# Routing edges with the fields as weights and slot one-hots as the moving side, made once per group of 32 columns

## The chip, the cores and the metric

One core of one Trainium2 chip runs the whole program in one launch. The metric is the device time of an execution in microseconds; the text calls the engines PE (TensorE, matmuls), PEld (its weight loads), DVE (VectorE), ACT (ScalarE), POOL (GpSimd) and SP (the queue that issues DMAs).

## The reference

A graph of 3125 nodes (64 features each) and 100,000 edges, sorted by destination node. Each edge has a source, a destination, a type (one of 500) and 64 attributes. Two networks run one after the other, each followed by an addition to its input and a layer norm:

```
deg, inv_deg = edges per destination, 1 / max(deg, 1)
nbr_r = segment_sum(edge_attr, dst) * inv_deg
layer(h, W, b) = relu(concat[h, segment_sum(h[src], dst) * inv_deg, nbr_r] @ W + b)      # network 0, two layers
scores = leaky_relu(s_h[src] + s_t[dst] + s_r[edge_type])                                 # network 1, two layers
w = segment_softmax(scores, src)
Z = segment_sum(0.85 * w * Z[dst], src) + 0.15 * h          # three times, two heads
ent = Z @ W_o + x
```

All of it rests on knowing, for each pair of node tiles (a source tile and a destination tile, 25 x 25 of 128 nodes), which edges run between them.

## The kernel before, in words

The kernel works on 25 tiles of 128 nodes (`NT`). Early on it loads the edges into SBUF as columns: 98 blocks (`EB`) of 8 columns (`BE`) with 128 edges each, one edge a partition. Because the edges are sorted by destination, those of destination tile t lie within a window of six blocks, 48 columns (`WIN`), that begins at block 4t.

The stage that the change rewrites is the second `with` block after the edge load (L407 to L597). It puts each edge of destination tile t into a slot of the block (source tile, t): 256 slots (`CAP`) for each of 25 source tiles, three small numbers (fields) for each. The result is `placed`, and from it later stages build all one-hot matrices. The steps for a tile t:

- `mark(t)` on DVE: `bucket` (L477) is one-hot over 27 source tiles for each of the 48 columns, `upto` (L480) its running sum, and `sent` (L485, three instructions) the fields at each edge's source tile, three fields by 25 source tiles, laid out [field, source tile, column] in bf16. The columns of one field number are 48 bf16 apart, so 96 bytes.
- `rank_edges(t)` on PE (L531, L532): six matmuls of 432 columns turn the running sums into each edge's rank in its bucket, in `psRank`.
- `place(t)` on DVE: `chosen` (L493) and `rank` (L497) pick each edge's own rank; then L503, 48 instructions, writes a one-hot over 256 slots for each column into `slot` [column, slot].
- `route(t)` on PE (L545): for each of 48 columns and each half of the slots, one matmul with 128 slots of `slot` as weights and the 75 field columns of `sent` moving, 96 in all, summed in `psFields`. In the trace's names the moving operand stands first: psFields<-sent,slot. ACT copies the result to `placed` (L592).

The same loop sums the edge attributes by node: ACT and POOL split the attributes into two halves (L585, L453), DVE's `mark_nodes` (L510) makes a one-hot over 96 nodes in fp32r, and `sum_attr` (L567) multiplies them, 32 matmuls a tile, into `psNodes`; ACT copies its banks to `attr_T` (L589).

The order of the work is written out by hand, engine by engine, and semaphores join the engines. DVE's loop is `mark(t + 1)`, `place(t)`, `mark_nodes` of t's four blocks; PE's is `rank_edges(t + 1)`, `route(t)`, `sum_attr` of the four blocks. `slot`, `sent`, `bucket` and `psFields` have two buffers. The wait for `routed` in `mark(t)` keeps `sent` of tile t from being written before route(t - 2) has ended:

```
if t >= 2:
    dve.wait_ge(routed, t - 1)
```

## Time and profile before

| | |
|---|---|
| median of 3 runs | 5640.13 us (5638.41 to 5643.79) |
| the profiled execution | 5639.7 us |
| its span, first to last instruction | 5637.9 us |
| PE, DVE, ACT, POOL busy | 3833.7, 4746.5, 2938.0, 458.7 us |
| the stage of this change | about 100 to 836 us |
| mean granted clock of TensorE over the span | 0.76 |

The page gives one execution: busy time of each engine, the span in 40 slices, the DMA queues, and the costliest groups of instructions by line. A matmul's duration runs from its start to the modelled end of its results, so in a stream of matmuls the distance between two starts is less than one's duration; the timeline merges such a stream into one row with its length and count, and length over count is the distance. Busy time is the time that some instruction of the group covers.

### The profile page before, as it was taken

The numbers are of one execution on the slowest core, as the hardware profiler recorded it, in microseconds if no ns is written. First come the engines' busy times: TensorE is split into PE (matmuls) and PEld (weight loads), VectorE is DVE, ScalarE is ACT, GpSimd is POOL, SyncE is SP. The second block draws the span as 40 slices with busy tenths as digits, with TensorE's granted clock in tenths as the row PEclk, the third lists the DMA queues.
The fourth block names the chain that finished last, engine by engine and source line by source line (L and its number), as shares of the span: only waits on it lengthen the run. The fifth ranks groups of instructions, "written<-read, shape, count | busy, mean of one in ns | idle before, by whom it ended". The sixth has DMA issues, their size and how long they took to land. (4 is left out here: it accounts for less than half of the span.)

```text
span 5637.9 us, 134673 instructions
## 1 busy us (share of the span) xinstructions
PE 3833.7 (68%) x51178; PEld 3380.7 (60%) x51179; DVE 4746.5 (84%) x6245; ACT 2938.0 (52%) x4397; POOL 458.7 (8%) x265
## 2 busy tenths in 40 slices
PE   2999996777794222268889899732221786997995
PEld 1777776666453111157779899711211775997994
DVE  4888876899313899999999999739999998999995
ACT  0111110677301455568868778515554786886883
POOL 0111110000000232200000000003232000000000
PEclk9755555788885555589989999855555998999997
DMA  1111107555740323323233233112322332332330
GB/s 39 38 38 38 38 12 269 203 219 222 259 148 0 111 105 110 110 94 109 89 106 110 76 123 110 58 40 97 114 105 82 123 110 82 111 110 88 111 116 29
DMA packets 118938, 585.31 MB, mean 104 GB/s; under 512 B 21746, under 2 KB 22770, under 8 KB 115564
## 3 DMA queue, kind: packets, MB, share of 16 engines
q1 hardware_dynamic: 104364, 501.02, 25.2%
q10 hardware_dynamic: 14400, 81.93, 3.6%
q8 instruction: 115, 1.88, 0.1%
q14 instruction: 59, 0.48, 0.0%
HBM read 479.37 MB, written 103.53 MB: 103 GB/s over the span
## 5 line engine op out<-in xcount | busy, mean ns | idle before, releaser
L2003 PE MATMUL f_l_spread_gps<-f__parts,f_l_spread_ot 128*128 128x128 bf16 (+1 forms) x22500 | 1195.9, 212 | 170.4 <-DMA f_l_spread_ot<-onehots 137.2
L2063 ACT ACTIVATE f_l_spread_halves<-f_l_spread_gw 128x1280 fp32r<-128x1280 f32 (+1 forms) x750 | 957.9, 1277 | 552.1 <-PE f_l_spread_aps L2014 331.2
L2003 PEld LDWEIGHTS f_l_spread_gps<-f__parts,f_l_spread_ot 128*128 128x128 fp8e4 x22500 | 1088.8, 99 | 235.5 <-DMA f_l_spread_ot<-onehots 138.2
L2014 PE MATMUL f_l_spread_aps<-f_l_spread_halves,f_l_spread_wide 128*128 128x256 f32 (+1 forms) x7500 | 1073.8, 290 | 117.1 <-DVE f_l_spread_halves L2037 116.2
L2032 DVE TENSOR_TENSOR f_l_spread_gw<-f_l_spread_gps,f__w_edge 128x1280 f32<-128x1280 f32 x750 | 1115.0, 1487 | 40.6 <-PE f_l_spread_gps L2003 39.9
L2037 DVE TENSOR_TENSOR f_l_spread_halves<-f_l_spread_gw,f_l_spread_halves 128x1280 fp32r<-128x1280 f32 (+1 forms) x750 | 1117.8, 1490 | 1.6 <-ACT f_l_spread_halves L2063 1.5
L2014 PEld LDWEIGHTS f_l_spread_aps<-f_l_spread_halves,f_l_spread_wide 128*128 128x128 f32 x7500 | 941.1, 189 | 142.3 <-issue 135.2
L2056 ACT ACTIVATE f_l_spread_wide<-f_l_spread_ot 128x1280 fp32r<-128x1280 fp8e4 x750 | 943.0, 1257 | 0.0
L2278 ACT ACTIVATE f_l_prod_a<-f_l_ot,f_l_shifted 128x128 bf16<-128x128 fp8e4 x2000 | 588.7, 386 | 287.4 <-DVE f_l_shifted L2187 287.4
L2294 POOL TENSOR_TENSOR f_l_prod_p<-f_l_ot,f_l_shifted 128x1024 bf16<-128x1024 fp8e4 x150 | 324.9, 2191 | 3151.1 <-DVE f_l_shifted L2187 3151.1
L545 PE MATMUL psFields<-sent,slot 128*128 128x75 bf16 x2400 | 452.2, 382 | 26.8 <-DVE slot L503 26.8
L1937 ACT ACTIVATE f_out<-f_psT 128x1024 fp8e4<-128x1024 f32 (+1 forms) x350 | 306.8, 943 | 251.6 <-PE f_psT L1911 165.2
L545 PEld LDWEIGHTS psFields<-sent,slot 128*128 128x128 bf16 x2400 | 334.4, 140 | 151.4 <-issue 43.0
L1883 DVE TENSOR_TENSOR f_out<-iotab,f_lows 128x1024 fp8e4<-128x1024 bf16 (+1 forms) x350 | 365.7, 1106 | 6.2 <-DVE f_lows L1877 4.3
L1911 PE MATMUL f_psT<-ident,f_out 128*128 128x128 fp8e4 x2500 | 217.8, 242 | 131.6 <-ACT f_out L1937 122.5
L592 ACT ACTIVATE placed<-psFields 128x75 bf16<-128x75 f32 x50 | 21.7, 630 | 533.0 <-PE psFields L545 533.0
L2148 PE MATMUL f_l_turn<-identb,f_l_merge 128*128 128x128 bf16 x100 | 18.8, 292 | 385.9 <-DVE f_l_merge L2222 385.9
L503 DVE TENSOR_SCALAR slot<-iota,rank 128x256 bf16<-128x256 bf16 x1200 | 280.4, 313 | 0.0
L1911 PEld LDWEIGHTS f_psT<-ident,f_out 128*128 128x128 fp8e4 x2500 | 172.0, 109 | 160.2 <-issue 142.3
L2148 PEld LDWEIGHTS f_l_turn<-identb,f_l_merge 128*128 128x128 bf16 x100 | 6.8, 104 | 388.9 <-issue 332.2
L2141 PE MATMUL f_l_pick<-f_l_stab,f_l_ot 128*128 128x6 bf16 x2500 | 73.8, 167 | 231.5 <-DMA f_l_ot<-onehots 231.5
L2141 PEld LDWEIGHTS f_l_pick<-f_l_stab,f_l_ot 128*128 128x128 fp8e4 x2500 | 70.8, 104 | 234.5 <-issue 214.6
(252 smaller groups left out, 4576.4 us busy)
## 6 DMA issues: line engine op xcount, KB each, us to landing
f_l_spread_ot<-onehots SPq DMA_DIRECT2D x300, 800.0 KB, 4.3
f_l_ot<-onehots SPq DMA_DIRECT2D x150, 800.0 KB, 5.9
onehots<-f_out ACTq DMA_DIRECT2D x100, 800.0 KB
f_ids<-f_id_dram SPq DMA_DIRECT2D x25, 1600.0 KB, 8.1
f_near_count<-edge_counts SPq DMA_DIRECT2D x50, 800.0 KB, 4.3
attr<-in_edge_attr SPq DMA_DIRECT2D x24, 1024.0 KB, 5.4
edge_counts<-f_count SPq DMA_DIRECT2D x25, 800.0 KB, 5.6
x<-in_x SPq DMA_DIRECT2D x1, 768.0 KB
```

The lines of the kernel that those rows point to most:

```text
L545: last = nc.tensor.matmul(psF[:, n, h * 3 * NT:(h + 1) * 3 * NT], slot[:, n, c, h * T:(h + 1) * T], sent[:, n, :, :, c].rearrange("p k s - ...
L1883: last = nc.vector.tensor_tensor(out8[:, n, 2 + k, 8 * i * T:(8 * i + m) * T].rearrange("p (c e) -> p c e", e=T), iotab[:, :].unsqueeze(1) ...
L1911: last = nc.tensor.matmul(psT[:, k, c * T:(c + 1) * T], out8[:, n, 2 + k, o:o + T], ident8[:, :], start=True, stop=True, skip_group_check= ...
L1937: nc.scalar.activation(out8[:, n, k, 8 * i * T:(8 * i + m) * T], psT[:, k, 0:m * T], ACT.Copy, saturate=False).then_inc(copied, 1)
L2003: last = nc.tensor.matmul(gps[:, (NS * n + i) % 2, j, 0:F], ot[:, n, 0, c * T:(c + 1) * T], table[:, c // BCH, part, :], start=(part == 0) ...
L2014: last = nc.tensor.matmul(aps[:, n, 0:2 * GW], wide[:, (NS * n + i) % 2, j, :], halves[:, (NS * n + i) % 2, j, :, :].rearrange("p k w -> p ...
L2032: nc.vector.tensor_tensor(heads, g, w.unsqueeze(3).to_broadcast([T, SU, H, D]), ALU.mult).then_inc(weighted, 1)
L2037: nc.vector.tensor_tensor(halves[:, b, :, 1, :], gw[:, i, :, :], halves[:, b, :, 0, :].bitcast(F32), ALU.subtract).then_inc(low, 1)
L2056: nc.scalar.activation(wide[:, b, :, :].rearrange("p c e -> p (c e)"), ot[:, n, 1, SU * i * T:SU * (i + 1) * T], ACT.Copy).then_inc(widene ...
L2063: nc.scalar.activation(halves[:, b, :, 0, :], gw[:, i, :, :], ACT.Copy).then_inc(high, 1)
L2278: last = nc.scalar.activation(prod_a[:, a, j, h, :], ot[:, n, 1, c * T:(c + 1) * T], ACT.Copy, scale=shifted[:, n, c, h:h + 1])
L2294: nc.gpsimd.tensor_tensor(prod_p[:, a, :, :, :], *factors(n, k), ALU.mult).then_inc(made_p, 1)
```

## The change

`route` swaps its operands. The 75 field columns of `sent` are now the weights, and the one-hots of all 256 slots are moving, so one matmul of 256 columns stands where two of 75 stood, and `psFields` holds fields by slots. Windows of neighbouring tiles overlap by 16 columns. The one-hots are therefore made for groups of 32 columns, each once (`place(g)`), from `group_rank`, which adds the ranks that an edge has in either window; group g serves tile g with all its columns and tile g + 1 with its last 16, which is tile g + 1's first third. `slot` is laid out [slot, column], so the 256 values of one column are 32 bf16 apart (64 bytes), and is made by two `tensor_tensor` instructions of 4096 elements in the place of 48 `tensor_scalar` of 256. `places`, `lanes` and `nodes96` are constants spread out ahead of the loop. Since `psFields` now has fields as rows, ACT copies it to `by_row`, PE turns it with two transposes (`turn`) into `psTurned`, and ACT copies that to `placed` (`keep`).

Along with it: `bucket` compares bf16 `tile_key` (made for each tile) with bf16 `lanes`; `chosen` is written [column, source tile], so its reduction reads runs, while `chosen` itself reads `psRank` and `bucket` in turned order; `mark_nodes` writes bf16 `nodes_b` and ACT widens that to fp32r `nodes`; `sent` has three buffers, `psNodes` two banks for three.

```diff
-                    dve.wait_ge(iotas, 3)
-                    nc.vector.tensor_copy(iota256[:, :], iotaf[:, :]).then_inc(consts, 1)
-                    dve.wait_ge(consts, 4)
+                    dve.wait_ge(iotas, 1)
+                    nc.vector.tensor_copy(lanes[:, :, :], lanef[:, 0:NB].unsqueeze(2).to_broadcast([T, NB, WIN])).then_inc(consts, 1)
+                    nc.vector.tensor_copy(nodes96[:, :, :], lanef[:, 0:NW].unsqueeze(2).to_broadcast([T, NW, BE])).then_inc(consts, 1)
+                    nc.vector.tensor_copy(places[:, :, :], lanef[:, :].unsqueeze(2).to_broadcast([T, CAP, GCOL])).then_inc(consts, 1)
+                    dve.wait_ge(consts, 6)
...
                     def mark(t):
                         n = t % 2
...
+                        nc.vector.tensor_scalar(tile_key[:, n, :], key[:, cols, :].rearrange("p b j -> p (b j)"), float(32 * t), None,
+                                                ALU.subtract).then_inc(keyed, 1)
...
+                        dve.wait_ge(keyed, t + 1)
+                        nc.vector.tensor_tensor(bucket[:, n, :, :], tile_key[:, n, :].unsqueeze(1).to_broadcast([T, NB, WIN]),
+                                                lanes[:, :, :], ALU.is_equal).then_inc(marked, 1)
...
-                        if t >= 2:
-                            dve.wait_ge(routed, t - 1)
+                        if t >= 3:
+                            dve.wait_ge(routed, t - 2)
                         for k in range(3):
-                            last = nc.vector.tensor_tensor(sent[:, n, k, :, :], bucket[:, n, 0:NT, :],
+                            last = nc.vector.tensor_tensor(sent[:, t % 3, k, :, :], bucket[:, n, 0:NT, :],
...
-                    def place(t):
+                    def pick(t):
...
+                        if t >= 1:
+                            dve.wait_ge(rank_set, t)
+                        nc.vector.tensor_tensor(chosen[:, :, :].rearrange("p c (g s) -> p c g s", g=3),
+                                                psR[:, :, 0:NB // 3 * WIN].rearrange("p g (s c) -> p c g s", c=WIN),
+                                                bucket[:, n, :, :].rearrange("p (g s) c -> p c g s", g=3), ALU.mult).then_inc(picked, 1)
...
-                        nc.vector.tensor_reduce(rank[:, n, :], chosen[:, :, :].rearrange("p s c -> p c s"), AX.X, ALU.add).then_inc(rank_set, 1)
-                        if t >= 2:
-                            dve.wait_ge(routed, t - 1)
+                        nc.vector.tensor_reduce(rank[:, n, :], chosen[:, :, :], AX.X, ALU.add).then_inc(rank_set, 1)
                         dve.wait_ge(rank_set, t + 1)
                         nc.vector.tensor_reduce(stat[:, 1, t:t + 1], rank[:, n, :], AX.X, ALU.max)
-                        for c in range(WIN):
-                            last = nc.vector.tensor_scalar(slot[:, n, c, :], iota256[:, :], rank[:, n, c:c + 1], None, ALU.is_equal)
...
+                    def place(g):
+                        n = (g + 1) % 2
+                        if g >= 1:
+                            dve.wait_ge(slotted, 2 * g)
...
+                        else:
+                            nc.vector.tensor_copy(group_rank[:, n, 0:SG], rank[:, g % 2, SG:2 * SG]).then_inc(grouped, 1)
+                            nc.vector.tensor_tensor(group_rank[:, n, SG:GCOL], rank[:, g % 2, 2 * SG:WIN], rank[:, (g + 1) % 2, 0:SG],
+                                                    ALU.add).then_inc(grouped, 1)
+                            now = 2 * g + 3
+                        dve.wait_ge(grouped, now)
+                        if g >= 1:
+                            dve.wait_ge(routed, g)
+                        for half in range(2):
+                            cs = slice(half * SG, (half + 1) * SG)
+                            nc.vector.tensor_tensor(slot[:, n, :, cs], group_rank[:, n, cs].unsqueeze(1).to_broadcast([T, CAP, SG]),
+                                                    places[:, :, cs], ALU.is_equal).then_inc(slotted, 1)
...
                     def mark_nodes(b):
                         if b >= 4:
-                            dve.wait_ge(summed, b - 3)
-                        nc.vector.tensor_tensor(nodes[:, b % 4, :, :], nodes96[:, :].unsqueeze(1).to_broadcast([T, BE, NW]),
-                                                node_rel[:, b, :].unsqueeze(2).to_broadcast([T, BE, NW]), ALU.is_equal).then_inc(noded, 1)
+                            dve.wait_ge(noded, b - 3)
+                        nc.vector.tensor_tensor(nodes_b[:, b % 4, :, :], node_rel[:, b, :].unsqueeze(1).to_broadcast([T, NW, BE]),
+                                                nodes96[:, :, :], ALU.is_equal).then_inc(node_hot, 1)
                     mark(0)
+                    mark(1)
+                    pick(0)
+                    place(-1)
                     for t in range(NT):
-                        if t + 1 < NT:
-                            mark(t + 1)
-                        place(t)
+                        if t + 2 < NT:
+                            mark(t + 2)
                         for b in blocks_of(t):
                             mark_nodes(b)
+                        if t + 1 < NT:
+                            pick(t + 1)
+                        place(t)
...
-                    def route(t):
-                        n = t % 2
-                        pe.wait_ge(sending, t + 1)
-                        if t >= 2:
-                            pe.wait_ge(kept, t - 1)
-                        for c in range(WIN):
-                            if c % SG == 0:
-                                pe.wait_ge(slotted, SLOT_GROUPS * t + c // SG + 1)
-                            for h in range(BCH):
-                                last = nc.tensor.matmul(psF[:, n, h * 3 * NT:(h + 1) * 3 * NT], slot[:, n, c, h * T:(h + 1) * T],
-                                                        sent[:, n, :, :, c].rearrange("p k s -> p (k s)"),
-                                                        start=(c == 0 and h == 0), stop=(c == WIN - 1 and h == BCH - 1), skip_group_check=True)
-                        last.then_inc(routed, 1)
+                    def route(g):
+                        n = (g + 1) % 2
+                        if g + 1 < NT:
+                            pe.wait_ge(sending, g + 2)
+                        for half in range(2):
+                            pe.wait_ge(slotted, 2 * (g + 1) + half + 1)
+                            if half == 1 and g >= 1 and g + 1 < NT:
+                                pe.wait_ge(rowed, g)
+                            for c in range(half * SG, (half + 1) * SG):
+                                if g >= 0:
+                                    last = nc.tensor.matmul(psF[:, g % 2, 0:CAP], sent[:, g % 3, :, :, SG + c].rearrange("p k s -> p (k s)"),
+                                                            slot[:, n, :, c], start=False, stop=(c == GCOL - 1), skip_group_check=True)
+                                if half == 1 and g + 1 < NT:
+                                    last = nc.tensor.matmul(psF[:, (g + 1) % 2, 0:CAP], sent[:, (g + 1) % 3, :, :, c - SG].rearrange("p k s -> p (k s)"),
+                                                            slot[:, n, :, c], start=(c == SG), stop=False, skip_group_check=True)
+                        if g >= 0:
+                            last.then_inc(routed, 1)
+
+                    def turn(t):
+                        pe.wait_ge(rowed, t + 1)
+                        if t >= 1:
+                            pe.wait_ge(kept, t)
+                        for h in range(BCH):
+                            last = nc.tensor.transpose(psT[:, h, :], by_row[:, t % 2, h * T:(h + 1) * T], identb[0:3 * NT + 1, 0:3 * NT + 1])
+                        last.then_inc(turned, 1)
 
...
+                    def keep(t):
+                        act.wait_ge(turned, t + 1)
+                        for h in range(BCH):
+                            last = nc.scalar.activation(placed[:, :, :, BCH * t + h], psT[:, h, 0:3 * NT].rearrange("p (k s) -> p k s", k=3), ACT.Copy)
+                        last.then_inc(kept, 1)
...
+                            act.wait_ge(node_hot, b + 1)
+                            nc.scalar.activation(nodes[:, b % 4, :, :], nodes_b[:, b % 4, :, :].rearrange("p n j -> p j n"), ACT.Copy).then_inc(noded, 1)
...
+                        if t >= 1:
+                            keep(t - 1)
                         act.wait_ge(routed, t + 1)
-                        for h in range(BCH):
-                            last = nc.scalar.activation(placed[:, :, :, BCH * t + h], psF[:, t % 2, h * 3 * NT:(h + 1) * 3 * NT].rearrange("p (k s) -> p k s", k=3),
-                                                        ACT.Copy)
-                        last.then_inc(kept, 1)
+                        if t >= 2:
+                            act.wait_ge(turned, t - 1)
+                        nc.scalar.activation(by_row[0:3 * NT, t % 2, :], psF[:, t % 2, 0:CAP], ACT.Copy).then_inc(rowed, 1)
+                    keep(NT - 1)
...
```

The order of instructions on DVE changes around the wait for the routing. Before, for one tile in the middle of the loop, from `mark(t + 1)` over `place(t)` to `mark_nodes` (the names are those of the tiles written and read):

```order
L477 TENSOR_TENSOR bucket<-key,tile_key 128x1296
L480 SCALAR_TENSOR_TENSOR upto<-within,bucket 128x1296
L485 TENSOR_TENSOR sent<-bucket,pay 128x1200 x3
L493 TENSOR_TENSOR chosen<-psRank,bucket 128x1296
L495 TENSOR_REDUCE stat<-upto 128x1
L497 TENSOR_REDUCE rank<-chosen 128x48
L501 TENSOR_REDUCE stat<-rank 128x1
L503 TENSOR_SCALAR slot<-iota,rank 128x256 x48
L510 TENSOR_TENSOR attr_nodes<-nodes,node_rel 128x768 x4
```

`sent` (L485) of tile t + 1 is the first to wait for a routing, that of tile t - 1; then come `chosen`, `rank` and `slot` of tile t. With the change, from `mark(t + 2)` over `mark_nodes` and `pick(t + 1)` to `place(t)`:

```order
L482 TENSOR_SCALAR tile_key<-key 128x48
L489 TENSOR_TENSOR bucket<-tile_key,lanes 128x1296
L492 SCALAR_TENSOR_TENSOR upto<-within,bucket 128x1296
L497 TENSOR_TENSOR sent<-bucket,pay 128x1200 x3
L545 TENSOR_TENSOR attr_nodes_b<-node_rel,nodes 128x768 x4
L507 TENSOR_TENSOR chosen<-psRank,bucket 128x1296
L510 TENSOR_REDUCE stat<-upto 128x1
L514 TENSOR_REDUCE rank<-chosen 128x48
L516 TENSOR_REDUCE stat<-rank 128x1
L530 CAST group_rank<-rank 128x16
L531 TENSOR_TENSOR group_rank<-rank 128x16
L539 TENSOR_TENSOR slot<-group_rank,places 128x256x16 x2
```

`mark` has moved one tile further ahead, and the attribute one-hots now stand between `sent` and the slots.

On PE, before, from the ranks of tile t + 1 over the routing of t to its attribute sums (the pair of rank matmuls comes three times):

```order
L531 MATMUL psRank<-upto,onesb 128x432
L532 MATMUL psRank<-bucket,minus_rest 128x432
L545 MATMUL psFields<-sent,slot 128x75 x96
L567 MATMUL psNodes<-attr_nodes,attr_halves 128x96 x32
L531 MATMUL psRank<-upto,onesb 128x432
L532 MATMUL psRank<-bucket,minus_rest 128x432
```

With the change, from the last matmuls of a routing over its attribute sums and the transposes to the next ranks, after whose three pairs the next routing begins:

```order
L589 MATMUL psFields<-slot,sent 75x256
L586 MATMUL psFields<-slot,sent 75x256
L589 MATMUL psFields<-slot,sent 75x256
L619 MATMUL psNodes<-attr_nodes,attr_halves 128x96 x32
L599 MATMUL psTurned<-identb,by_row 128x76 x2
L571 MATMUL psRank<-upto,onesb 128x432
L572 MATMUL psRank<-bucket,minus_rest 128x432
```

A routing is 32 matmuls of L586 (tile t) and 16 of L589 (tile t + 1's first third) with 75 weight columns and 256 moving ones, where 96 with 128 and 75 stood; two transposes (L599) follow the attribute sums.

## Rows read from the trace of the kernel before

**Rows 1.** The page: span, busy time of each engine, slices of the granted clock.
```profile
span 5637.9 us, 134673 instructions
...
PE 3833.7 (68%) x51178; PEld 3380.7 (60%) x51179; DVE 4746.5 (84%) x6245; ACT 2938.0 (52%) x4397; POOL 458.7 (8%) x265
...
PEclk9755555788885555589989999855555998999997
```

**Rows 2.** Timeline, stage's start and end: start us, us, engine, line, what, count.
```profile
99.96 1.14 DVE L462 MEMSET within<- 128x1296 bf16 x1 [0.22 <-issue]
...
101.60 1.51 DVE L477 TENSOR_TENSOR bucket<-key,tile_key 128x1296 bf16<-128x1296 f32 x1
...
106.82 0.57 PE L531 MATMUL psRank<-upto,onesb 128*128 128x432 bf16 x1
...
107.18 0.57 PE L532 MATMUL psRank<-bucket,minus_rest 128*128 128x432 bf16 x1
...
125.11 18.08 PE L545 MATMUL psFields<-sent,slot 128*128 128x75 bf16 x96 [2.64 <-DVE slot L503]
...
811.86 1.82 DVE L510 TENSOR_TENSOR attr_nodes<-nodes,node_rel 128x768 fp32r<-128x768 f32 x2
...
812.14 18.08 PE L545 MATMUL psFields<-sent,slot 128*128 128x75 bf16 x96
...
835.76 0.24 ACT L597 ACTIVATE attr_T<-psNodes 128x96 f32<-128x96 f32 x1
```

**Rows 3.** Timeline of one tile, 308.9 to 345 us, DVE, PE and ACT.
```profile
308.93 2.86 DVE L480 TENSOR_TENSOR_SCAN upto<-within,bucket 128x1296 bf16<-128x1296 bf16 x1
...
314.86 7.04 PE L567 MATMUL psNodes<-attr_nodes,attr_halves 128*128 128x96 f32 x32
...
315.21 0.87 ACT L592 ACTIVATE placed<-psFields 128x75 bf16<-128x75 f32 x2 [21.15 <-PE psFields L545]
...
315.22 2.17 DVE L485 TENSOR_TENSOR sent<-bucket,pay 128x1200 bf16<-128x1200 bf16 x3 [3.43 <-PE psFields L545]
...
316.88 0.63 ACT L585 ACTIVATE attr_halves<-attr 128x512 fp32r<-128x512 f32 x1 [0.79 <-PE psNodes L567]
...
317.31 1.50 DVE L493 TENSOR_TENSOR chosen<-psRank,bucket 128x1296 f32<-128x1296 f32 x1
...
321.48 11.03 DVE L503 TENSOR_SCALAR slot<-iota,rank 128x256 bf16<-128x256 bf16 x48
...
325.61 18.08 PE L545 MATMUL psFields<-sent,slot 128*128 128x75 bf16 x96 [1.52 <-DVE slot L503]
...
332.43 3.56 DVE L510 TENSOR_TENSOR attr_nodes<-nodes,node_rel 128x768 fp32r<-128x768 f32 x4
```

**Rows 4.** Table by stretch: us, busy us per engine, PEclk, DMA share, GB/s.
```profile
147.00:176.00 29.00, 27.49 (x138) 21.48 (x138) 25.50 (x62) 3.56 (x7) 5.43 (x5) 1.00 0.11 37
...
321.00:349.60 28.60, 27.08 (x137) 21.07 (x136) 25.04 (x62) 3.39 (x6) 5.28 (x5) 0.50 0.10 38
```

**Rows 5.** Waits of PE and DVE, 120 to 832 us: total us, times, longest us.
```profile
PE psFields L545 <- DVE slot L503: 26.8, 19, 2.6
...
DVE sent L485 <- PE psFields L545: 78.3, 23, 3.4
```

**Rows 6.** Groups by line and shape, 0 to 1200 us: busy us, mean ns | idle before.
```profile
L545 PE MATMUL psFields<-sent,slot 128*128 128x75 bf16 x2400 | 452.2, 382 | 26.8 <-DVE slot L503 26.8
...
L510 DVE TENSOR_TENSOR attr_nodes<-nodes,node_rel 128x768 fp32r<-128x768 f32 x98 | 87.1, 950 | 0.0
...
L497 DVE TENSOR_REDUCE rank<-chosen 128x48 f32<-128x1296 f32 x25 | 60.0, 2400 | 0.0
...
L477 DVE TENSOR_TENSOR bucket<-key,tile_key 128x1296 bf16<-128x1296 f32 x25 | 38.6, 1544 | 0.0
...
L361 DVE CAST node_i<-psE 128x784 int32<-128x784 f32 x2 | 1.9, 970 | 1.8 <-PE psE L343 1.8
```

**Rows 7.** Timeline, PE alone, from 949.85 us: a run of small matmuls.
```profile
949.85 3.21 PE L1791 MATMUL f_psQ<-rel_parts,f_is_id 125*128 125x16 bf16 x115
```

More of the change, by code:

```diff
@@ L309, in gnn_program @@
             pay = sb("pay", [T, 3, EB + 4, BE], BF16, ctx)
-            node_rel = sb("node_rel", [T, EB, BE], F32, ctx)
+            node_rel = sb("node_rel", [T, EB, BE], BF16, ctx)
             in_window = sb("in_window", [T, 1], F32, ctx)
@@ L363, in _ @@
                     dve.wait_ge(s_iota, 1)
-                    ln.step(nc.vector.tensor_tensor(node_rel[:, :, :], at(1), first_node[:, :].unsqueeze(2).to_broadcast([T, EB, BE]), ALU.subtract))
+                    ln.step(nc.vector.tensor_tensor(node_relf[:, :, :], at(1), first_node[:, :].unsqueeze(2).to_broadcast([T, EB, BE]), ALU.subtract))
+                    nc.vector.tensor_copy(node_rel[:, :, :], node_relf[:, :, :])
                     nc.vector.tensor_scalar(node_i[:, 2, :, :], node_i[:, 0, :, :], 7, None, ALU.logical_shift_right).then_inc(chain, 1)
@@ L385, in _ @@
                     nc.vector.tensor_scalar(pay[:, 1, real, :], seen[:, 0, :, :], 1.0, None, ALU.add)
-                    ln.step(nc.vector.tensor_scalar(seen[:, 1, :, :], node_rel[:, :, :], 0.0, None, ALU.is_ge))
-                    ln.step(nc.vector.scalar_tensor_tensor(out=seen[:, 0, :, :], in0=node_rel[:, :, :], scalar=float(NW), in1=seen[:, 1, :, :],
+                    ln.step(nc.vector.tensor_scalar(seen[:, 1, :, :], node_relf[:, :, :], 0.0, None, ALU.is_ge))
+                    ln.step(nc.vector.scalar_tensor_tensor(out=seen[:, 0, :, :], in0=node_relf[:, :, :], scalar=float(NW), in1=seen[:, 1, :, :],
                                                            op0=ALU.is_lt, op1=ALU.mult))
@@ L392, in gnn_program @@
             with ExitStack() as c2:
-                tile_key = sb("tile_key", [T, NT, NB], F32, c2)
-                nodes96 = sb("nodes96", [T, NW], F32, c2)
-                iota256 = sb("iota256", [T, CAP], BF16, c2)
-                iotaf = sb("iotaf", [T, CAP], F32, c2)
+                lanef = sb("lanef", [T, CAP], F32, c2)
+                lanes = sb("lanes", [T, NB, WIN], BF16, c2)
+                nodes96 = sb("nodes96", [T, NW, BE], BF16, c2)
+                GCOL = 4 * BE
+                places = sb("places", [T, CAP, GCOL], BF16, c2)
                 within = sb("within", [T, NB, WIN], BF16, c2)
@@ L399, in gnn_program @@
                 minus_rest = sb("minus_rest", [T, T], BF16, c2)
+                tile_key = sb("tile_key", [T, 2, WIN], BF16, c2)
                 bucket = sb("bucket", [T, 2, NB, WIN], BF16, c2)
                 upto = sb("upto", [T, 2, NB, WIN], BF16, c2)
-                chosen = sb("chosen", [T, NB, WIN], F32, c2)
+                chosen = sb("chosen", [T, WIN, NB], F32, c2)
                 rank = sb("rank", [T, 2, WIN], F32, c2)
-                sent = sb("sent", [T, 2, 3, NT, WIN], BF16, c2)
@@ L405, in gnn_program @@
-                slot = sb("slot", [T, 2, WIN, CAP], BF16, c2)
+                group_rank = sb("group_rank", [T, 2, GCOL], BF16, c2)
+                sent = sb("sent", [T, 3, 3, NT, WIN], BF16, c2)
+                slot = sb("slot", [T, 2, CAP, GCOL], BF16, c2)
+                by_row = sb("by_row", [3 * NT + 1, 2, CAP], BF16, c2)
                 attr = sb("attr", [T, 2, 4, BE, D], F32, c2)
                 halves = sb("attr_halves", [T, 4, BE, 2, D], FR, c2)
+                nodes_b = sb("attr_nodes_b", [T, 4, NW, BE], BF16, c2)
@@ L500, in place @@
                         dve.wait_ge(rank_set, t + 1)
                         nc.vector.tensor_reduce(stat[:, 1, t:t + 1], rank[:, n, :], AX.X, ALU.max)
-                        for c in range(WIN):
-                            last = nc.vector.tensor_scalar(slot[:, n, c, :], iota256[:, :], rank[:, n, c:c + 1], None, ALU.is_equal)
-                            if c % SG == SG - 1:
-                                last.then_inc(slotted, 1)
+                    def place(g):
+                        n = (g + 1) % 2
+                        if g >= 1:
+                            dve.wait_ge(slotted, 2 * g)
+                        if g < 0:
+                            nc.vector.memset(group_rank[:, n, 0:SG], 0.0)
+                            nc.vector.tensor_copy(group_rank[:, n, SG:GCOL], rank[:, 0, 0:SG]).then_inc(grouped, 1)
+                            now = 1
+                        elif g == NT - 1:
+                            nc.vector.tensor_copy(group_rank[:, n, :], rank[:, g % 2, SG:WIN]).then_inc(grouped, 1)
+                            now = 2 * g + 2
+                        else:
[10 more added lines that the diff above has]
+                                                    places[:, :, cs], ALU.is_equal).then_inc(slotted, 1)
@@ L566, in sum_attr @@
                                 fresh = j == 0 and o == 0 and (b == 0 or b % 16 == 15)
[L567 removed]
+                                last = nc.tensor.matmul(psN[:, bank % 2, o:o + y - x], halves[:, b % 4, j, :, :].rearrange("p k d -> p (k d)"),
                                                         nodes[:, b % 4, j, x:y], start=fresh, stop=(j == BE - 1), skip_group_check=True)
@@ L570, in _ @@
                     rank_edges(0)
+                    rank_edges(1)
+                    route(-1)
                     for t in range(NT):
-                        if t + 1 < NT:
-                            rank_edges(t + 1)
+                        if t + 2 < NT:
+                            rank_edges(t + 2)
                         route(t)
```

45 lines of the change are left out of this document (22 added, 23 removed).

## The prediction

> **What bounds the kernel now.** I read the page's slices first, then the table by stretch, the timeline of a tile, the groups of PE and DVE in the stage, and the waits. The change touches one stage only, from 99.96 to 836.0 us of a span of 5637.9 [rows 1, 2]; what follows it reads the same `placed` and `attr_T` and is left as it is. The reader is to see three things.
>
> First, the stage is a loop over 25 tiles that TensorE sets. The route matmuls of one tile take 18.08 us and those of tiles 0 and 24 start 687.0 us apart [rows 2, 3], so a tile takes 28.6 us. In a tile of 28.6 us PE is busy for 27.1 and DVE for 25.0 [rows 4]. PE goes round: 96 route matmuls (18.1), 32 attribute matmuls (7.0), six rank matmuls 0.36 us apart (2.2), then 1.3 us until DVE has slots [rows 2, 3, 5]. DVE waits 3.4 us each time for the routing to end before it writes `sent` [rows 3, 5]. Both engines are nearly full, so shortening one of them gains little unless the other shrinks too.
>
> Second, the price of one route matmul. 96 start in 18.08 us: 187 ns each, for 75 moving columns. Neither the weights nor the streaming explains that. Weights of 125 x 128 bf16 with 16 moving columns come every 27.9 ns (115 in 3.21 us) [rows 7], and 432 contiguous columns take 0.36 us, 0.83 ns a column, so 75 should take 62 ns [rows 2]. What is special is the step: `sent[:, n, :, :, c]` reads one bf16 every 96 bytes. 187 ns over 75 columns is **2.49 ns a column**, three times the contiguous price. The last batch of 96 ran while DVE was nearly idle and took the same 18.08 us [rows 2], so it isn't contention.
>
> Third, the clock. The row for 321 to 349.6 us prints 0.50, the lower level of 1.2 GHz; the row for 147 to 176 prints 1.00, yet a tile takes as long in both, and the rank matmuls at 107 us go at 1.2 GHz [rows 2, 4]. I cost everything at 1.2 GHz, the level of nearly the whole stage.
>
> **The change, part by part: PE.** 2400 route matmuls of 75 columns become 1200 of 256: 16 ahead of tile 0, 48 for each of tiles 0 to 23, 32 for the last. Moving is now `slot[:, n, :, c]`, one bf16 every 64 bytes; weights are 75 columns of `sent` every 96 bytes. If a stepped column costs what it costs now, a matmul takes 256 x 2.49 = **637 ns**, a tile 48 x 637 = 30.6 us for 18.1. The price for a step of 64 bytes is in no row. Bounds: below, 0.83 ns (contiguous), so 213 ns; between, DVE's reduction over every 48th fp32 (192 bytes), 2400 ns for 1296 elements [rows 6], 1.74 to 1.85 ns each with a fixed part of 0.15 us or none; 1.80 gives 461 ns; above, one more cycle of 1.2 GHz, 3.33 ns. I take 2.49: the same engine, operand side and element size, and the nearest step. The weight load, even at 75 x 2.49 = 187 ns, lies under 637 ns: if that cover went, 48 x 0.187 = 9.0 us a tile would come on top. Two transposes a tile add about 0.4 us. Attribute and rank matmuls stay.
>
> The Trainium skill (TensorE: Matmul & The Clock Gate, Back-to-back issue gap) has N / 1.2 ns from one matmul to the next at the lower clock; that would be 62 ns for today's matmuls and 213 ns for the new ones. This trace disagrees for today's, with 187 ns. The Trainium skill (SBUF — State Buffer, Specifications) also says that a line is 16 bytes and that a reader needs two hits in a line for full speed; steps of 96 and of 64 bytes both break that, and the 187 ns agree in direction.
>
> **DVE.** Contiguous fp32 costs 1.04 ns an element plus 0.15 us (1296 in 1.50, 768 in 0.95), and bf16 on all sides half as much (1200 in 0.72) [rows 3, 6]. So: 48 `slot` instructions (11.0 us a tile) become two of 4096 bf16, 4096 x 0.52 + 0.1 = 2.23 us each. `mark_nodes` goes from 3.56 to 4 x 0.5 = 2.0. `bucket` goes from 1.5 to 0.8, with a 0.15 `tile_key`. The reduction over contiguous `chosen` costs 1.5 for 2.4, but `chosen` now reads `bucket` every 96 bytes: 1296 x 2.49 + 0.15 = 3.4 for 1.5 (2.5 at 1.80 ns). Its PSUM side should be free, as reading `psE` in the turned order costs 0.97 us for 784 [rows 6]. DVE's tile falls from 25.0 to about 18 us.
>
> **The order decides what this is worth.** Both `sent` of tile t+2 and `place(t)` wait for route(t-1) to end. Queued behind the first wait are `mark_nodes(t)`, `pick(t+1)` and `place(t)`. From the end R of a routing, DVE does: release 0.04, `sent` 2.17, `mark_nodes` 2.0, `chosen` 3.4, two small reductions 0.3, `rank` 1.5, waits 0.1, `group_rank` 0.3, first half of `slot` 2.23: **12.1 us**. PE meanwhile does attributes 7.0, transposes 0.4, and the ranks, which need `chosen` (R + 7.6): ready at R + 9.8, it waits 2.3 us for the slots. ACT's work (four copies of 0.63 and four new ones of 768 elements, 0.8 to 2.1 each, the row copy 0.4, `placed` 0.9: at most 12 us a tile) fits into the routing and costs nothing as long as a tile takes over 20 us; POOL's subtractions too.
>
> **Sum.** Tile: 12.1 + 30.6 + 0.2 for the last matmul to drain = 42.9 us. Constants add 0.5 + (1296 + 768 + 8192) x 1.04 = 11.6 us (`places` above all; 6 if paired), so `mark(0)` starts near 112.9. Then `mark` 6.1 twice, `pick(0)` 5.2, `place(-1)` 4.8, `mark(2)` 6.1, nodes 2.0, `pick(1)` 5.3, half a slot 2.6: route(0) starts at 151.1. 23 tiles of 42.9, less 2.2 for the missing last `sent`, give 1135.6; routing 30.8; attributes and transposes 7.3; last routing 32 x 0.637 + 0.2 = 20.6; last attributes and copies 7.5. The stage ends at 1201.8 instead of 836.0: +365.8, and 0.5 for the bf16 copy of `node_rel`. Against the profiled execution's 5639.7 us that is **6006 us**; the median of the runs, 5640.1, is the same within 0.01%.
>
> **Rivals.** The total moves by 303 us per ns of column price (23 x 12.3 + 12.3 + 8.2 thousand columns), so each is one number.
> 1. A stepped column costs nothing extra at 64 bytes: 213 ns, 10.2 us a tile, tile 22.5 us, DVE's 18 below it. 6006 - 1.66 x 303 = **5503 us**, faster. Place: the stream of `slot` columns. It decides from 1.28 ns a column down, where the total meets 5640. For it speaks that only one step is shown and the 187 ns could have another cause; against it, that the small matmuls show weights cheap and the rank matmuls contiguous columns [rows 2, 7]. It is what the Trainium skill's rule from the TensorE page would give.
> 2. The price is 1.80 ns, as in DVE's reduction: **5797 us**. For it: larger steps cost less there than 2.49; against: another engine, at 192 bytes.
> 3. 3.33 ns or more, because a step of 64 bytes is a power of two: **6260 us**. No row speaks for it.
> 4. The change doesn't do what it says: were the slots still made for each tile, the count would stay at 2400. The order of instructions shows 1200, so it gets no chance of its own.
>
> **How the numbers follow.** 2.49 ns (6006): 0.67. 1.80 (5797): 0.14. No extra (5503): 0.14. Near 1.28, no change: 0.01. Over 3.3: 0.04. The likeliest case's own range is 5968 (`chosen` at 2.5, paired constants) to 6091 (`mark_nodes` and `slot` not in pairs: 1.6 + 2.1 us over 23 tiles). With the 1.80 case the range is 5750 to 6100; rivals 1 and 3 stay out. Faster by over 0.2%, about what a measurement of this kernel can tell from no change: 0.14; within: 0.01; slower: 0.85.
>
> **What would show it.** psFields matmuls 0.64 us apart, PE busy with them for about 765 us (now 452); PE idle before them some 2.3 us a tile on `slot`; DVE idle 25 us a tile ahead of `sent`, waiting for psFields; `slot` 2.2 us each; the granted clock still 0.50; the stage ending near 1200 us. Matmuls 0.21 us apart would prove me wrong, as would a DVE that never waits for PE.

## The result, and the profile after

The changed kernel takes **5775.39 us** (median of 4 runs, 5770.74 to 5779.57) against 5639.27 for the kernel before in the same series: ratio **1.0241**, 95% interval 1.0223 to 1.0259. So it is slower, as forecast, but by 136 us where the forecast said 366. The 5775 lies just inside the range, next to rival 2 (5797).

The page after, as in [rows 1]. PE's and DVE's busy shares tell nothing of the step that matters; the line to look at is the timeline.

```profile
span 5774.5 us, 131553 instructions
...
PE 3911.5 (68%) x50014; PEld 3317.0 (57%) x50029; DVE 4596.5 (80%) x5177; ACT 3086.9 (53%) x4520; POOL 472.9 (8%) x263
...
PEclk9999999988877555559989989955555899998997
```

The stage's start and end, as in [rows 2] (timeline: start us, us, engine, line, what, count). It ends at 967.15 us, against 836.0 before and 1201.8 in the forecast.

```profile
103.35 4.42 DVE L474 CAST places<-lanef 128x8192 bf16<-128x8192 f32 x1
...
147.00 7.58 PE L586 MATMUL psFields<-slot,sent 128*75 128x256 bf16 x17 [3.05 <-DVE slot L539]
...
966.91 0.24 ACT L661 ACTIVATE attr_T<-psNodes 128x96 f32<-128x96 f32 x1
```

One tile, as in [rows 3]: first DVE from the end of a routing to the next, then PE.

```profile
505.67 2.17 DVE L497 TENSOR_TENSOR sent<-bucket,pay 128x1200 bf16<-128x1200 bf16 x3 [14.97 <-PE psFields L589]
507.76 3.04 DVE L545 TENSOR_TENSOR attr_nodes_b<-node_rel,nodes 128x768 bf16<-128x768 bf16 x4
510.73 3.34 DVE L507 TENSOR_TENSOR chosen<-psRank,bucket 128x1296 f32<-128x1296 f32 x1
...
514.17 1.50 DVE L514 TENSOR_REDUCE rank<-chosen 128x48 f32<-128x1296 f32 x1
...
516.10 4.49 DVE L539 TENSOR_TENSOR slot<-group_rank,places 128x4096 bf16<-128x4096 bf16 x2
...
521.69 2.86 DVE L492 TENSOR_TENSOR_SCAN upto<-within,bucket 128x1296 bf16<-128x1296 bf16 x1
539.52 2.17 DVE L497 TENSOR_TENSOR sent<-bucket,pay 128x1200 bf16<-128x1200 bf16 x3 [14.97 <-PE psFields L589]
```

```profile
514.52 0.57 PE L572 MATMUL psRank<-bucket,minus_rest 128*128 128x432 bf16 x1
514.88 0.57 PE L571 MATMUL psRank<-upto,onesb 128*128 128x432 bf16 x1
...
518.54 7.58 PE L586 MATMUL psFields<-slot,sent 128*75 128x256 bf16 x17 [2.01 <-DVE slot L539]
525.94 0.61 PE L589 MATMUL psFields<-slot,sent 128*75 128x256 bf16 x1
526.37 0.61 PE L586 MATMUL psFields<-slot,sent 128*75 128x256 bf16 x1
...
538.87 0.61 PE L589 MATMUL psFields<-slot,sent 128*75 128x256 bf16 x1
```

What to see: routing matmuls now start 0.43 us apart (525.94 to 526.37; all 48 from 518.54 to 539.3), not the 0.637 forecast. A column at a step of 64 bytes costs 431 / 256 = **1.68 ns**. The chain is there as described: DVE idles 15.0 us ahead of `sent`, and from the routing's end at 505.63 to the next one's start at 518.54 it takes 12.9 us. Most tiles start 33.85 us apart, some 33.4, 33.76 on average (28.6 before, 42.9 forecast); a tile's length below is such an average. Rank matmuls of 432 columns stay 0.36 us apart, the lower level, although the table by stretch prints a granted clock of 1.00 here:

```profile
300.00:600.00 300.00, 275.50 (x825) 173.13 (x824) 169.87 (x162) 86.54 (x102) 52.76 (x36) 1.00 0.10 32
```

The groups, as in [rows 6] but from 100 to 980 us and, for L545, from 300 to 900 us; and the waits, as in [rows 5], for 120 to 960 us.

```profile
L586 PE MATMUL psFields<-slot,sent 128*75 128x256 bf16 x800 | 414.5, 610 | 46.3 <-DVE slot L539 46.3
L589 PE MATMUL psFields<-slot,sent 128*75 128x256 bf16 x400 | 240.4, 608 | 4.1 <-DVE slot L539 4.1
...
L545 DVE TENSOR_TENSOR attr_nodes_b<-node_rel,nodes 128x768 bf16<-128x768 bf16 x76 | 51.3, 734 | 0.0
```

```profile
DVE sent L497 <- PE psFields L589: 323.8, 22, 15.0
...
PE psFields L586 <- DVE slot L539: 46.3, 23, 3.1
```

PE is busy with the routing for 655 us (765 forecast, 452 before) and waits 46.3 / 23 = 2.0 us a tile for slots (2.3 forecast).

### The profile page after: what moved, and what is told of

The parts are those of the page before. It is cut to its first block and busy times, and to the rows that moved or that the text cites. A ratio compares the mean times of both kernels' runs of the same rounds, so it can differ in the third digit from the quotient of the medians.

```text
span 5774.5 us, 131553 instructions
## 1 busy us (share of the span) xinstructions
PE 3911.5 (68%) x50014; PEld 3317.0 (57%) x50029; DVE 4596.5 (80%) x5177; ACT 3086.9 (53%) x4520; POOL 472.9 (8%) x263
## 5 line engine op out<-in xcount | busy, mean ns | idle before, releaser
L586 PE MATMUL psFields<-slot,sent 128*75 128x256 bf16 x800 | 414.5, 610 | 46.3 <-DVE slot L539 46.3
L497 DVE TENSOR_TENSOR sent<-bucket,pay 128x1200 bf16<-128x1200 bf16 x75 | 54.2, 777 | 323.8 <-PE psFields L589 323.8
L586 PEld LDWEIGHTS psFields<-slot,sent 128*75 128x75 bf16 x800 | 176.2, 223 | 218.7 <-issue 218.7
L589 PE MATMUL psFields<-slot,sent 128*75 128x256 bf16 x400 | 240.4, 608 | 4.1 <-DVE slot L539 4.1
```

The lines of the kernel that those rows point to most:

```text
L586: last = nc.tensor.matmul(psF[:, g % 2, 0:CAP], sent[:, g % 3, :, :, SG + c].rearrange("p k s -> p (k s)"), slot[:, n, :, c], start=False, ...
```

## The experiments

Each kernel was measured four times against the kernel before, except the first, which ran once and is read for its trace alone. Columns of the timelines are as above.

**1. The price of a step, by itself.** Behind the stage of the kernel before stands a block of matmuls without waits between them, 24 of a kind, whose data lie in one buffer of ones; only number of columns and step change. Nothing of the kernel is left out.

```
for r in range(24):
    matmul(pps[:, r % 2, 0:256], pwt, pmv[:, 0:256*s].rearrange("p (n u) -> p n u", u=s)[:, :, 0], ...)
```

> The kernel before with one block added behind the routing stage, in which PE multiplies a constant tile by itself, 24 matmuls for each of some thirty cases: 75 or 256 moving columns at steps of 2 to 288 bytes, weights at steps of 2, 64 and 96 bytes, and some cases again behind 48 matmuls of 512 contiguous columns. It computes nothing new; its own time is no answer, the distance between two starts in each case is. Theory A (the step in bytes sets the price of a moving column): 75 columns at 96 bytes 187 ns and at 64 bytes about 126 ns; 256 columns at 64 bytes 431 ns and at 96 bytes about 637 ns; contiguous 62 and 213 ns. Theory B (a fixed part and a part by column that fit both kernels: 86 ns + 1.35 ns a column, whatever the step): 75 columns 187 ns and 256 columns 431 ns at both steps. Which other steps are cheap is open.

Timeline of PE; L617 steps 8 bytes, L618 16, L621 64, L623 96, L625 128; L633 and L634 are 256 columns at 64 and 96 bytes; L645 and L646 are 256 columns contiguous and at 64 bytes, right behind 48 matmuls of 512 contiguous columns; L649 and L651 are 75 columns at 96 bytes and contiguous, each right behind 24 such matmuls. L638 to L643 have 16 contiguous moving columns and differ in the weights: 128 contiguous, 128 at 64 and at 96 bytes, 75 contiguous, 75 at 64 and at 96.

```profile
876.13 1.70 PE L615 MATMUL psProbe<-probe_moving,probe_weights 128*128 128x75 bf16 x24 [40.28 <-DVE probe_moving L610]
...
879.15 1.85 PE L617 MATMUL psProbe<-probe_moving,probe_weights 128*128 128x75 bf16 x24
880.83 3.41 PE L618 MATMUL psProbe<-probe_moving,probe_weights 128*128 128x75 bf16 x24
...
890.55 3.27 PE L621 MATMUL psProbe<-probe_moving,probe_weights 128*128 128x75 bf16 x24
...
897.48 4.67 PE L623 MATMUL psProbe<-probe_moving,probe_weights 128*128 128x75 bf16 x24
...
905.32 3.26 PE L625 MATMUL psProbe<-probe_moving,probe_weights 128*128 128x75 bf16 x24
...
947.10 10.51 PE L633 MATMUL psProbe<-probe_moving,probe_weights 128*128 128x256 bf16 x24
957.43 15.54 PE L634 MATMUL psProbe<-probe_moving,probe_weights 128*128 128x256 bf16 x24
...
1003.78 0.81 PE L638 MATMUL psProbe<-probe_moving 128*128 128x16 bf16 x24
...
1007.51 1.74 PE L641 MATMUL psProbe<-probe_moving 128*75 128x16 bf16 x24
1009.10 3.22 PE L642 MATMUL psProbe<-probe_moving 128*75 128x16 bf16 x24
1012.17 3.72 PE L643 MATMUL psProbe<-probe_moving 128*75 128x16 bf16 x24
...
1027.91 2.78 PE L645 MATMUL psProbe<-probe_moving,probe_weights 128*128 128x256 bf16 x24
1030.53 10.49 PE L646 MATMUL psProbe<-probe_moving,probe_weights 128*128 128x256 bf16 x24
...
1063.45 4.64 PE L649 MATMUL psProbe<-probe_moving,probe_weights 128*128 128x75 bf16 x24
...
1074.42 1.00 PE L651 MATMUL psProbe<-probe_moving,probe_weights 128*128 128x75 bf16 x24
```

The clock granted during four pieces of it (table by stretch, columns as in [rows 4]): L617, the first and the second part of L646, and L649.

```profile
879.50:880.80 1.30, 1.30 (x22) 1.30 (x20) 0.00 (x0) 0.00 (x0) 0.00 (x0) 1.00 0.00 0
1030.60:1036.40 5.80, 5.80 (x15) 1.53 (x14) 0.00 (x0) 0.00 (x0) 0.00 (x0) 1.00 0.00 0
1036.60:1040.80 4.20, 4.20 (x11) 1.18 (x10) 0.00 (x0) 0.00 (x0) 0.00 (x0) 0.50 0.00 0
1063.50:1067.10 3.60, 3.60 (x21) 2.57 (x20) 0.00 (x0) 0.00 (x0) 0.00 (x0) 1.00 0.00 0
```

From start to start, ns a matmul of 75 columns, by step in bytes:

```
step   2   4   8   16   32   48   64   80   96  112  128  160  192  256  288
ns    63  63  70  135  137  133  129  160  187  140  128  149  129  129  137
```

For 256 columns: 451 ns at 16 bytes, 430 at 64, 128, 192 and 256, 640 at 96. So the 187 ns of [rows 3] is the step, as argued, and not a fixed part of each matmul (theory B, which had 187 ns at 64 bytes too). 96 bytes is the dearest step in the table: 2.49 ns a column, where 64 bytes costs 1.68.

This price doesn't follow the clock. At a granted clock of 1.00 contiguous columns take 109 ns for 256 (L645) and 35 for 75 (L651). At 64 bytes all 24 matmuls of L646 start 430 ns apart, while the granted clock falls from 1.00 to 0.50 on the way; at 96 bytes 75 columns take 187 ns at 1.00 (L649) and at 0.50 (L623). The 8 bytes of L617 were measured at 1.00: 70 ns is close to the 63 of contiguous columns at the lower level, but twice their 35 at the upper one. A step of 4 bytes costs nothing extra at the lower level; experiment 10 bounds it at the upper one.

The Trainium skill (SBUF — State Buffer, Specifications) asks for two hits in each 16-byte line; this trace agrees in that the price doubles between 8 bytes (two hits, 70 ns) and 16 bytes (one hit, 135). It disagrees in that two hits don't give the full speed of the upper level, 35 ns.

**2. The forecast's own step, in the changed kernel.** `slot` gets 16 unused columns, so that its step is 96 bytes; nothing else changes.

```
-slot = sb("slot", [T, 2, CAP, GCOL], BF16, c2)
+slot = sb("slot", [T, 2, CAP, GCOL + 16], BF16, c2)
```

> The changed kernel with slot padded, so that the 256 moving values of a column stand 96 bytes apart instead of 64. Theory A: 637 ns a matmul in the place of 431, 1200 x 0.206 = 247 us more than the changed kernel, near 6020 us, what the prediction had. Theory B: 431 ns, no change, 5775 us.

Measured 6023.54 us, ratio 1.0675 (1.0657 to 1.0693), tiles 43.8 us apart (42.9 forecast). Its routing matmuls start 0.64 us apart, so experiment 1's price holds for the kernel's own data too. With the price that the forecast took, the kernel lands 18 us from the forecast's 6006: the other terms nearly add up, and the step of 64 against 96 bytes alone is 248 us.

**3. The same step in the kernel before.** `sent` padded from 96 to 128 bytes.

```
-sent = sb("sent", [T, 2, 3, NT, WIN], BF16, c2)
+sent = sb("sent", [T, 2, 3, NT, WIN + 16], BF16, c2)
```

> The kernel before with sent padded, so that its 75 moving values stand 128 bytes apart instead of 96. Theory A, if 128 bytes cost what 64 do: 126 ns a matmul, routing 12.1 us a tile instead of 18.1, and the tile then ends with DVE at 25 to 26.5 us: 50 to 85 us faster than before. If 128 bytes cost what 96 do, or by theory B: no change.

Measured 5550.55 us, ratio 0.9836 (0.982 to 0.9852): a pad of 32 bytes makes the kernel before 1.6% faster. Routing falls from 18.1 to 12.3 us, the tile only from 28.6 to 25.2: DVE, which had 25.0 us to do [rows 4], still has that much. From 300 to 600 us it is busy 298 of 300 us and waits for nothing, so it sets the tile.

**4. The changed kernel with contiguous slots.** `slot` is laid out [column, slot]; each column is written by one `tensor_scalar`, as in the kernel before, 32 a group instead of 48 a tile.

```
-slot = sb("slot", [T, 2, CAP, GCOL], BF16, c2)
+slot = sb("slot", [T, 2, GCOL, CAP], BF16, c2)
...
-nc.vector.tensor_tensor(slot[:, n, :, cs], group_rank[...], places[:, :, cs], ALU.is_equal)
+for c in range(half * SG, (half + 1) * SG):
+    nc.vector.tensor_scalar(slot[:, n, c, :], iota256, group_rank[:, n, c:c + 1], None, ALU.is_equal)
```

> The changed kernel with slot laid out [column, slot] as before, so that the moving columns are contiguous, and written by 32 tensor_scalar instructions of 256 elements a tile instead of two of 4096. Theory A: 213 ns a matmul, routing 10.2 us a tile instead of 20.7, the first half of the slots 1.4 us later: 8.9 us less a tile, near 5550 us, 90 us faster than before. Theory B: 431 ns still, and 1.4 us a tile more: 5810 us.

Measured 5508.78 us, ratio 0.9764 (0.9748 to 0.978), tile 23.5 us, routing 8.6. Timeline of PE:

```profile
405.06 3.90 PE L586 MATMUL psFields<-slot,sent 128*75 128x256 bf16 x17 [3.90 <-DVE slot L539]
408.76 0.42 PE L589 MATMUL psFields<-slot,sent 128*75 128x256 bf16 x1
408.97 0.42 PE L586 MATMUL psFields<-slot,sent 128*75 128x256 bf16 x1
```

The matmuls start 213 ns apart, 0.83 ns a column: this is the price of rival 1. The change's idea holds; its layout takes the gain back. Later in each routing they come 148 ns apart, where contiguous columns at the upper level would take 109: what is left is the weights, 75 columns at 96 bytes, 149 ns in experiment 1. That the total lies so near rival 1's 5503 is in part chance: here the routing is 1.6 us a tile shorter than its 10.2, by the upper level, while the chain from a routing's end to the next one's start is 14.7 us and not 12.1; half the slots alone take 3.2 us for 2.23.

**5. The order on DVE.** In the changed kernel `mark` is split, and DVE goes mark, pick, place, send, mark_nodes; the slots of group g wait for routing g - 1, which is enough for their double buffer.

```
+if t + 1 < NT: pick(t + 1)
+place(t)
+if t + 2 < NT: send(t + 2)
 for b in blocks_of(t): mark_nodes(b)
-if t + 1 < NT: pick(t + 1)
-place(t)
```

> The changed kernel with DVE's order altered: the ranks and slots of a tile are made ahead of the sent instructions that wait for the routing, and slot's own wait asks for the routing two groups back, which is the last reader of its buffer. Theory A (column price, and behind it the chain that starts at each routing's end): from the end R of a routing PE then goes through attributes 7.1, transposes 0.4 and ranks 2.2 and finds the slots ready, so R + 9.7 in the place of R + 12.9: 3.2 us less in 24 tiles, near 5698 us. Theory C (the order costs nothing, because PE's own 30 us a tile set the pace): within 10 us of the changed kernel's 5775.

Measured 5693.43 us, ratio 1.0097 (1.008 to 1.0115), tile 30.4 us. PE no longer waits for `slot`: it is busy all 300 us from 300 to 600. Tiles now take 29.67 us where the attribute sums are 32 matmuls and 31.35 where they are 40. So the chain cost some 82 us of the 136; the dear columns keep the kernel 1% behind the one before even without it.

**6. Both of 4 and 5.**

> The kernel of e4 (contiguous slots by 32 tensor_scalar) with the order of e5. Theory A: the tile, 23.4 us in e4, can't fall below DVE's own work of about 22.2 us: near 5480 us. Theory C: no change, 5509 us.

Measured 5432.75 us, ratio 0.9634 (0.9615 to 0.9652), tile 20.4 us. DVE sets it, busy 296 of 300 us, and has less to do than I had reckoned: its `mark_nodes` shrank to 0.55 us each, from 0.80 in experiment 4.

**7. Slots in pairs.** The layout [pair of columns, slot, 2] puts a column's values 4 bytes apart, a step that experiment 1 shows free at the lower level, and can still be written by two large instructions.

```
-slot = sb("slot", [T, 2, CAP, GCOL], BF16, c2)
+slot = sb("slot", [T, 2, GCOL // 2, CAP, 2], BF16, c2)
...
-slot[:, n, :, c]
+slot[:, n, c // 2, :, c % 2]
```

> The changed kernel with slot laid out [pair of columns, slot, 2], still two tensor_tensor instructions of 4096: the moving values stand 4 bytes apart, a step that cost nothing for 75 columns in e1. Theory A: matmuls of 213 ns at the lower clock and down to 148 ns at the higher one, where the weights of 75 columns at 96 bytes (150 ns in e1) set them, and first half slots of 2.2 us against e4's 3.4: 1.1 us less a tile than e4, near 5482 us. If a step of 4 bytes only looked free at 75 columns, or DVE leaves its pair mode on runs of two: 5560 us or more.

Measured 5473.87 us, ratio 0.9706 (0.969 to 0.9723), tile 22.2 us, routing 8.3, slots 2.29 us each. The matmuls again start 213 ns apart and later 148. This kernel has what rival 1 assumed, large slot instructions and cheap columns, and ends 29 us below its 5503. The routing is 1.9 us a tile shorter by the upper level and the chain, 13.8 us, longer by nearly as much; the rest of the 29 us isn't worked out.

**8. Pairs and the order of 5.**

> The kernel of e7 with the order of e5. Theory A: DVE's work of about 20.2 us a tile sets it, PE's is 17 to 20: 3.2 us less a tile than e4, near 5432 us, the fastest of all. Theory C: as e7.

Measured **5393.83 us**, ratio 0.9565 (0.9549 to 0.9581), tile 18.55 us: 4.35% faster than the kernel before. No other kernel here is faster; experiment 10 is level with it. Timeline of DVE over one tile:

```profile
325.37 2.16 DVE L501 TENSOR_TENSOR sent<-bucket,pay 128x1200 bf16<-128x1200 bf16 x3
327.45 1.96 DVE L551 TENSOR_TENSOR attr_nodes_b<-node_rel,nodes 128x768 bf16<-128x768 bf16 x4
...
330.51 3.84 DVE L492 TENSOR_TENSOR_SCAN upto<-within,bucket 128x1296 bf16<-128x1296 bf16 x1
334.27 3.32 DVE L511 TENSOR_TENSOR chosen<-psRank,bucket 128x1296 f32<-128x1296 f32 x1
...
339.62 4.49 DVE L544 TENSOR_TENSOR slot<-group_rank,places 128x4096 bf16<-128x4096 bf16 x2
344.04 1.47 DVE L501 TENSOR_TENSOR sent<-bucket,pay 128x1200 bf16<-128x1200 bf16 x2
```

No wait stands ahead of any of them: DVE sets the tile now. `mark_nodes` is at 1.96 us, but the scan has gone from 2.86 to 3.84; a subtraction of POOL, 330.24 to 331.63 us, is running when it starts. That leads to the next experiment.

**9. POOL beside DVE.** In the changed kernel POOL subtracts one of eight attribute groups of a block only; the low halves of the others are zeros, set once, so the attribute sums lack their low parts.

```
-tensor_tensor(halves[:, b % 4, :, 1, :], attr[:, t % 2, b % 4, :, :], halves[:, b % 4, :, 0, :], ALU.subtract)
+tensor_tensor(halves[:, b % 4, 0:1, 1, :], attr[:, t % 2, b % 4, 0:1, :], halves[:, b % 4, 0:1, 0, :], ALU.subtract)
```

> The changed kernel, but POOL subtracts only the first of the eight attribute groups of a block (64 columns instead of 512); the low halves of the other seven are zeros, set once, so the attribute sums lack their low parts. Everything else is as in the changed kernel. Theory A, DVE's node marks are slow (3.04 us for four in a tile, 1.95 for the first four of the stage) because POOL's subtractions run beside them: the four take 2.0 us in steady state and the tile is shorter by 1.1 to 1.5 us, 33.85 to about 32.5, the total about 5745. Theory B, something else stretches them (ACT reading the same buffer, PE): they keep 3.04 us, the tile 33.85, the total 5775.

Measured 5757.35 us, ratio 1.0207 (1.019 to 1.0224), tile 32.87 us against 33.76. Group, 300 to 900 us, of this kernel:

```profile
L548 DVE TENSOR_TENSOR attr_nodes_b<-node_rel,nodes 128x768 bf16<-128x768 bf16 x78 | 40.0, 571 | 0.7 <-ACT attr_nodes L650 0.7
```

A mean of 571 ns instead of 734, and 18 us of the total: theory A in direction, though less than its size (32.5 us and 5745 expected); POOL still comes four times a tile. The changed kernel's own trace shows the two meet:

```profile
508.02 1.44 POOL L457 TENSOR_TENSOR attr_halves<-attr,attr_halves 128x512 fp32r<-128x512 f32 x1 [25.98 <-ACT attr_halves L645]
...
508.23 1.64 DVE L545 TENSOR_TENSOR attr_nodes_b<-node_rel,nodes 128x768 bf16<-128x768 bf16 x1
```

Of the tile's four node marks this one starts while POOL subtracts. It takes 1.64 us and ends 0.4 us behind POOL; the other three take 0.55 us each. The Trainium skill (SBUF — State Buffer, Who interferes with whom) says that DVE and GpSimd share one pair of ports and the later of two such instructions waits for the other; the trace agrees, as the mark's 1.64 us are about what POOL had left (1.2 us) and the mark's own work.

**10. Pairs, order and a step of 128 bytes for the weights.** As 8, with `sent` padded as in 3.

> The pairs layout with the new order, and sent padded so that its 75 weight columns stand 128 bytes apart instead of 96. Weight loads of 75 columns at 96 bytes came every 149 ns in the price table, at 64 bytes every 129 ns; 128 bytes was not measured on the weight side, on the moving side it cost 128 ns. Theory A, the weights set the pace of the routing and step prices hold on the weight side too: matmuls 129 ns apart, the routing of a tile 6.3 us instead of 7.5. DVE was busy 272.5 of 300 us, so the tile can fall from 18.56 by at most about 0.9 us, and I expect 5375 to 5390 for 5394. Theory B, 148 ns is not a matter of the step: no change in the matmuls, 5394.

Measured 5398.58 us, ratio 0.9572 (0.9556 to 0.9588): no difference from experiment 8 (0.9565, 0.9549 to 0.9581). Timeline of PE, routing of one tile:

```profile
326.88 0.30 PE L599 MATMUL psFields<-slot,sent 128*75 128x256 bf16 x1
327.02 0.29 PE L596 MATMUL psFields<-slot,sent 128*75 128x256 bf16 x1
```

The matmuls come 133 ns apart instead of 148, so the step's price holds on the weight side, and 256 moving columns at 4 bytes take no more than 133 ns at the upper level. The tile stays at 18.57 us, because PE isn't what bounds it any more. My 5375 to 5390 was too hopeful: the 272.5 of 300 us that I took for DVE's load reached beyond the end of the loop; from 200 to 500 us DVE is busy 296 us in experiment 8.

## Why the prediction was right in its sign and wrong in its size

**The step that failed: the price of a stepped moving column, 2.49 ns taken at 64 bytes, 1.68 ns measured.** "I take 2.49: the same engine, operand side and element size, and the nearest step." That the price is one of the step in bytes was right. That the nearest step is the best guide was wrong: the price isn't smooth in the step, and the one step that the trace showed, 96 bytes, is the dearest of fifteen. Rival 2's 1.80 ns, from DVE's reduction at 192 bytes, was the better guess, and had 0.14. By the forecast's own 303 us per ns the error of 0.81 ns is 245 us; 231 were missed, as smaller errors the other way took some back. Experiment 2 is the proof: with the step at 96 bytes the changed kernel takes 6023.5.

The other steps:
- **Stage.** The end at 967.15 against 1201.8 is 234.7 us early. It splits into -245 for the column price; -4.1 for the first routing's start (147.0 for 151.1: `places` took 4.42 us and not 8.5, the pairing that was held open); +17 for the chain, 12.9 for 12.1 us over 22 tiles; -4 for tile 23, which came 27.6 us after tile 22 where the forecast's terms give 31.6 at the measured column price and chain. Together -236. What follows the stage took 5 us more than reckoned (4809 for 4804), 0.1%, which I don't explain.
- **Chain.** The order of DVE's work behind the wait was read right: `sent` 2.17, `chosen` 3.34 (3.4 forecast), `rank` 1.50, half a slot 2.4 (2.23). Only `mark_nodes` was off: 1.95 us for the four at the stage's start, 3.04 in each later tile, as POOL runs there (experiment 9 shows at least 0.65 of the 1.1 to be POOL's). Experiment 5 shows that the chain was worth 82 us.
- **DVE's idle time** ahead of `sent` was 15.0 us a tile, not 25: the routing that it waits for was 9.9 us shorter.
- **Weights.** That 75 stepped weight columns lie under the matmul held at 431 ns. In experiments 4 and 7, where the matmul shrank, they came out at 148 ns.
- **Clock.** Rank matmuls at 1.2 GHz confirm the level. By experiment 1 the price of stepped columns is the same at either level, which the forecast hadn't asked. It matters where columns are cheap: from 300 to 600 us the granted clock is 0.66, 0.72 and 0.74 in experiments 4, 7 and 8, so part of their gain is the clock.
- **Rival 1** (5503) failed for the kernel as changed. Its price came true once the step was taken out, 213 ns in experiments 4 and 7; its total was met (5508.78) partly by chance.
- **Range.** The two terms named for 5968, 0.9 us for each `chosen` and 5.6 us of constants, make about 28 us, so 5978. Nothing else rests on it.
- **What would show it**: matmuls 0.64 us apart and a stage that ends near 1200 us were named as signs, and neither came. The wait on `slot` and the `slot` durations did.

The Trainium skill's rule of N / 1.2 ns (TensorE: Matmul & The Clock Gate, Back-to-back issue gap) would be 213 ns for 256 columns; the trace has 431 ns with the step of 64 bytes and agrees, with 213 ns, only where the columns are contiguous (experiment 4) or 4 bytes apart (experiment 7).

## What to carry to other kernels

Read the step in bytes of every operand that TensorE streams: 4 bytes cost nothing extra at the lower level of the clock, 8 bytes cost twice the contiguous price at the upper one, 16 bytes and more mostly 1.7 to 2.0 ns a column, 80 bytes 2.1 and 96 bytes 2.5. Where a layout must be stepped, pairs of bf16 side by side (4 bytes) let VectorE write in few large instructions and TensorE read 256 columns in 213 ns at the lower level and at most 133 at the upper. One measured step doesn't give the price of another, so measure the very step before costing a change by it. When an engine's fixed order puts a wait for the slow phase ahead of work that the next phase needs, moving that wait behind the work can pay as much as a faster instruction (82 us here).

## What I had not expected of the hardware

- A stepped column costs the same at both levels of TensorE's clock: 430 ns for 256 columns at 64 bytes, 187 for 75 at 96, where the upper level takes contiguous ones to 109 and 35.
- The clock fell to the lower level while TensorE was never idle: in the middle of the 24 stepped matmuls of L646, from 1.00 to 0.50, after contiguous ones had brought it up. No run shows why.
- The price isn't smooth: 64 bytes 129 ns, 80 bytes 160, 96 bytes 187, 112 bytes 140, 128 bytes 128 (75 columns).
- The weight side has a similar pattern (experiment 1, lower level): 128 contiguous columns every 27 ns, 75 contiguous every 66, 75 at 64 bytes every 128, at 96 every 149. That 75 cost more than 128 is in line with the Trainium skill (TensorE: Matmul & The Clock Gate, Weight-path perf modes), which has the fast load for 128 columns only.
- The four node marks of a tile stretch from 1.95 to 3.04 us by the one that starts while POOL subtracts, and the scan from 2.86 to 3.84 us where the order puts it there (experiment 8).
